# A decoder layer on one core: loops written out, value products in eight steps, and another order of TensorE's work in a chunk

## The chip, the core and the metric

One NeuronCore of a Trainium2 chip runs the kernel. The metric is the time of one execution on the device in microseconds (us). Each engine (TensorE or PE, VectorE or DVE, ScalarE or ACT, GpSimd or POOL, and SyncE or SP, which only issues DMAs here) has its own in-order instruction stream, and they meet through semaphores.

## The reference

One decoder layer over 64 sequences of 128 tokens, width 128, all in fp32:

```python
x = layernorm(x + self_attention(x))          # 16 heads of width 8
x = layernorm(x + cross_attention(x, ctx))    # ctx: 77 tokens of width 96
x = layernorm(x + experts(x))                 # 8 experts, 128 -> 512 -> 128
```

The self-attention is done twice with the same weights, in chunks of 16 neighbouring tokens and in chunks of 16 tokens that lie 3 apart, and the two outputs are added ahead of the projection `Wo`. The expert part computes, for each of the 8 experts, `down(silu(x W_gate) * (x W_up))` for all tokens and adds them up with weights `cw` per token and expert, which come from two softmaxes. The kernel folds `cw` into the input of the up product (`xs = x * cw`).

## The kernel before, in words

The 64 sequences are taken in 16 groups of T = 4, so that a group has 512 tokens. A group has two parts: attention (with cross-attention and router) and experts. The experts of group f run interleaved with the attention of group f + 1. The kernel starts with group 0's attention alone (in it the expert weights are loaded too, in 24 pieces, each split into a high and a low fp32r part by ACT and POOL), then come groups 1 to 15 in pairs of this kind, and at the end group 15's experts alone.

**Experts.** They are 32 chunks (8 experts times 4 chunks of 128 hidden columns). A product with fp32 precision is made of three fp32r matmuls of 128x512 (function `three`, L578 to L580: high by high, high by low, low by high). A chunk n has three products: gate(n) into a bank of `ring`, up(n) into another, and down(n - 3), which adds into `y_ps`. In between, ACT computes silu of the gate (L809), DVE multiplies it with the up product into `sh` (L1014), ACT rounds that to `hH` (L773), and POOL forms the rest `hL` (L1117). down(n) needs `hH` and `hL` of chunk n. Once per expert TensorE also transposes the scaled tokens `xs` (L411).

**The order of work.** Every engine's stream comes from `walk`: for n in 0 to 31 and for places 0, 1, 2 it first emits the experts' work of that chunk and place (`run_ffn`) and then the attention steps that the table `AT` puts there. `AT["PE"][("wo",)] = (14, 1)` means: on TensorE, step `wo` follows what chunk 14 has in place 1. On TensorE place 0 holds the gate product, place 1 the up product, place 2 the down product. In chunk 0 the down product of the previous group's chunk 29 stands ahead of the gate. Since every engine is in order, the table sets what stands behind what, while the semaphores set when it may run.

**Value products.** Step `av` (L509) multiplies the probabilities with the values: 544 small matmuls a group, of 64x32 weights and 10 to 16 columns, with one weight load each. They come in four steps (p, phase), each of which takes two sequences and 136 matmuls. From the second step on each waits on `av_done`, a semaphore that TensorE itself raises when the step before is complete. In the table two steps stand at (11, 2) and two at (13, 0). Step `oc` of ACT (L720) reads the result.

**Loops.** Groups 2 to 15 are one loop (`Fori`) on each engine, whose body is the stream of one group; SP's loop runs over 2 to 14. In it the values that the semaphores are compared with come from registers. L645 is the line of TensorE's loop. Groups 0 and 1 and the end are written out.

Of the kernel before, what the change touches and what calls it, by code (L numbers as in the profile page):

```python
# [34 lines left out]
P = 128  # L35
HEADS, HD = 16, 8
CHUNK, DIL = 16, 3
QUAD = 4
# [50 lines left out]
def atrous_half(r):  # L89
# [49 lines left out]
def build_decoder(nc, x, ctx, cst, WqT, WkT, WvT, WoT, bq, bk, bv, bo, Wxq, Wxk, Wxv, bxq, bxk, bxv,  # L139
# [13 lines left out]
    with ExitStack() as stack:  # L153
# [155 lines left out]
        def _(sp):  # L309
# [78 lines left out]
            with sp.Fori(2, G - 1) as i:  # L388
                walk("SP", no_ffn, run_att(i, before=i - 2))
# [7 lines left out]
        def _(pe):  # L397
# [16 lines left out]
            def run_att(g, first=False):  # L414
# [15 lines left out]
                def step(name, args):  # L430
# [51 lines left out]
                    elif name == "av":  # L482

                        p, phase = args
                        t = pair[PAIR["av"]]
                        if phase == 0:
                            pe.wait_ge(pt_ready, 2 * g + p + 1)
                        if p or phase:
                            pe.wait_ge(av_done, 3 * g + 2 * p + phase)
                        if p == 0 and phase == 0:  # L490
                            pe.wait_ge(vloc_in, 16 * LOC_DMAS * (g + 1))
                            pe.wait_ge(vatr_in, 16 * ATR_DMAS * (g + 1))
                            pe.wait_ge(s_ready, 3 * g + 2)
                        pe.sem_inc(av_open, 1)
                        for b in range(2 * p, 2 * p + 2):
                            local = [(phase, j, BLK * j + CHUNK * phase, 1, CHUNK) for j in range(NLOC)]
                            s = 1 - phase
                            far = [(s, NLOC + r, r + DIL * CHUNK * s, DIL, CHUNK) for r in range(DIL)]
                            for j, r, half in PARTS:
                                if half == s:  # L500
                                    far.append((s, j, DIL * BLK + r, DIL, len(atrous_half(r))))
                            for n in range(max(len(local), len(far))):
                                for x in range(QUAD):
                                    for bank, blocks in ((0, local), (1, far)):
                                        if n < len(blocks):
                                            s, j, at, step_, k = blocks[n]
                                            rows = slice(CHUNK * QUAD * s, CHUNK * QUAD * (s + 1))
                                            at += b * P
                                            ins = nc_pe.matmul(  # L509
                                                t[BLK * x:BLK * (x + 1), bank, at:at + step_ * (k - 1) + 1:step_],  # L510
                                                Vcol[rows, b, j, x], Pt[rows, b, j, x // 2, x % 2, 0:k],
                                                start=True, stop=True)
                        ins.then_inc(pair_done[PAIR["av"]] if p and phase else av_done, 1)
# [81 lines left out]
            def run_ffn(f, before, after):  # L595

                def chunk(n, place):
# [19 lines left out]
                    elif place == 1:  # L617
                        if c == 0:
# [10 lines left out]
                        if n == 4:  # L629
                            pe.wait_ge(r3_ready, f)  # L630
                            down(f, 0)
                    else:
                        if n < 2 and before is not None:
                            down(before, NCH - 2 + n)
                        elif n >= 4:
                            down(f, n - 3)
# [536 lines left out]
```

## Time and profile before

| what | value |
|---|---|
| median of 3 runs | 1716.54 us (1716.38 to 1716.70) |
| the profiled execution's own time | 1724.91 us |
| its span | 1723.1 us |
| mean granted TensorE clock | 0.943 |
| PE busy | 1576.3 us, 91% |
| POOL busy | 1119.9 us, 65% |
| ACT busy | 1055.2 us, 61% |
| DVE busy | 855.1 us, 50% |
| the 16 DMA engines, in the mean | 9% |

The page lists busy time of each engine, the chain of waits that ended last, the costliest groups of instructions and the DMA queues. "PE" is the matmul, "PEld" the weight load that overlaps it. The end of a matmul is modelled: two matmuls of 512 columns start 0.23 us apart and are each shown as 0.39 us long, so that times between starts are what counts. "Idle before" names what released the engine; "issue" means that the profile shows nothing that it waited for.

### The profile page before, as it was taken

Reading aid. Unit: us, or ns where it says so; the run is one execution under the profiler, and the core shown is the slowest. Engines: PE = TensorE matmul, PEld = TensorE weight load, DVE = VectorE, ACT = ScalarE, POOL = GpSimd, SP = SyncE. Lnnn points to the kernel's source line nnn. Section 1 sums busy time; section 2 is a strip of 40 time slices with the busy share of each in tenths; the row PEclk is TensorE's granted clock in tenths of the full one; section 3 lists DMA queues with packets and bytes.
Section 4 is the critical chain, followed back from the end, with each engine's and each line's share of the span. In section 5 each row is a group of like instructions: output and inputs, shape, how many; then the busy total and the mean of one; then the engine's idle time right before and its main releaser. Section 6 shows DMA issues by size and latency. Waiting matters only on the chain.

```text
span 1723.1 us, 46659 instructions
## 1 busy us (share of the span) xinstructions
PE 1576.3 (91%) x17414; PEld 1285.3 (75%) x17414; DVE 855.1 (50%) x1738; ACT 1055.2 (61%) x1892; POOL 1119.9 (65%) x972
## 2 busy tenths in 40 slices
PE   3488999999999999999999999999999999999997
PEld 2367878777777877777777777877777777777876
DVE  4244545645546554554645455553554645455543
ACT  2355757657576765657657575765657656575764
POOL 5555767747567685766757566684756757566675
PEclk8579999989999999999999998998999999999999
DMA  4310010101001010010101001010010101001000
GB/s 118 84 32 3 18 24 1 40 2 27 15 1 40 1 40 2 22 20 1 40 2 29 13 10 32 1 40 2 23 19 1 40 2 31 11 4 29 0 7 6
DMA packets 123805, 36.07 MB, mean 21 GB/s; under 512 B 85746, under 2 KB 121588, under 8 KB 123636
## 3 DMA queue, kind: packets, MB, share of 16 engines
q1 hardware_dynamic: 122400, 32.97, 8.4%
q8 instruction: 156, 2.56, 0.6%
q10 hardware_dynamic: 1236, 0.44, 0.1%
q14 instruction: 13, 0.11, 0.0%
HBM read 21.80 MB, written 11.57 MB: 19 GB/s over the span
## 4 chain that ended last, share of the span: by engine, by line
PE 75%; issue 11%; POOL 10%; ACT 1%; DVE 1%; ACTq 0%; POOLq 0%; DMA 0%; DVEq 0%
PE ring L578 12%; PE ring L580 11%; PE ring L579 11%; POOL hL L1117 7%; PE pair L509 6%; PE y_ps L578 6%; PE pair L418 5%; PE y_ps L580 5%; PE y_ps L579 5%; PE ring L411 3%; POOL xs L1112 1%; PE pair L520 1%; PE pair L427 1%; PE pair L518 1%; PE pair L557 1%
## 5 line engine op out<-in xcount | busy, mean ns | idle before, releaser
L1117 POOL TENSOR_TENSOR hL<-sh,hH 128x512 fp32r<-128x512 f32 x512 | 655.9, 1290 | 439.2 <-ACT hH L773 439.1
L1014 DVE TENSOR_TENSOR sh<-sh,ring 128x512 f32<-128x512 f32 x512 | 350.8, 685 | 477.8 <-PE ring L580 323.9
L809 ACT ACTIVATE sh<-ring 128x512 f32<-128x512 f32 x512 | 306.9, 599 | 352.4 <-PE ring L580 318.5
L773 ACT CAST hH<-sh 128x512 fp32r<-128x512 f32 x512 | 314.9, 615 | 0.4 <-DVE sh L1014 0.4
L578 PE MATMUL y_ps<-hH,wH 128*128 128x512 f32 x512 | 218.8, 427 | 27.8 <-POOL hL L1117 27.8
L578 PE MATMUL ring<-x2H,wH 128*128 128x512 f32 x512 | 220.3, 430 | 2.1 <-DVE x2L L990 2.1
L578 PE MATMUL ring<-xsH,wH 128*128 128x512 f32 x512 | 220.1, 430 | 0.0
L580 PE MATMUL ring<-xsH,wL 128*128 128x512 f32 x512 | 206.5, 403 | 1.3 <-issue 1.3
L579 PE MATMUL ring<-xsL,wH 128*128 128x512 f32 x512 | 206.2, 403 | 0.0
L579 PE MATMUL ring<-x2L,wH 128*128 128x512 f32 x512 | 204.7, 400 | 0.0
L580 PE MATMUL ring<-x2H,wL 128*128 128x512 f32 x512 | 204.6, 400 | 0.0
L580 PE MATMUL y_ps<-hH,wL 128*128 128x512 f32 x512 | 201.9, 394 | 0.0
L579 PE MATMUL y_ps<-hL,wH 128*128 128x512 f32 x512 | 201.7, 394 | 0.0
L509 PE MATMUL pair<-late,Vst 64*32 64x16 f32 (+2 forms) x8704 | 107.7, 216 | 66.8 <-issue 61.9
L509 PEld LDWEIGHTS pair<-late,Vst 64*32 64x32 f32 x8704 | 99.3, 145 | 83.7 <-issue 83.7
L578 PEld LDWEIGHTS y_ps<-hH,wH 128*128 128x128 f32 x512 | 98.8, 193 | 58.5 <-issue 37.2
L1112 POOL TENSOR_TENSOR xs<-x,cw 128x512 f32<-128x512 f32 x128 | 134.5, 1050 | 11.7 <-DVE cw L979 7.0
L985 DVE TENSOR_TENSOR xsL<-ring,xsH 128x512 fp32r<-128x512 f32 x112 | 76.4, 682 | 106.3 <-ACT xsH L779 106.3
L578 PEld LDWEIGHTS ring<-xsH,wH 128*128 128x128 f32 x512 | 98.9, 193 | 28.8 <-DVE sh L1014 5.8
L1058 POOL TENSOR_TENSOR qo<-qv,cs 128x1024 f32<-128x1024 f32 x64 | 119.9, 1894 | 0.0
L580 PEld LDWEIGHTS ring<-xsH,wL 128*128 128x128 f32 x512 | 99.6, 195 | 24.7 <-issue 2.0
L578 PEld LDWEIGHTS ring<-x2H,wH 128*128 128x128 f32 x512 | 98.2, 192 | 23.4 <-issue 2.5
(143 smaller groups left out, 2478.5 us busy)
## 6 DMA issues: line engine op xcount, KB each, us to landing
x_in<-in_x SPq DMA_DIRECT2D x16, 256.0 KB, 3.0
v_loc<-vS SPq DMA_DIRECT2D x64, 64.0 KB, 1.8
Vst<-v_loc SPq DMA_DIRECT2D x128, 32.0 KB, 1.9
out<-yo SPq DMA_DIRECT2D x16, 256.0 KB, 2.3
v_atr<-vS SPq DMA_DIRECT2D x48, 64.0 KB, 2.0
Vst<-v_loc SPq DMA_DIRECT2D x192, 8.0 KB, 1.7
Vst<-v_atr SPq DMA_DIRECT2D x128, 24.0 KB, 1.8
sh<-in_w_gate SPq DMA_DIRECT2D x8, 256.0 KB, 4.2
```

Of the source, the lines that this page charges most:

```text
L418: ins = nc_pe.matmul(bank[BLK * 2 * s:BLK * 2 * (s + 1)], q[s], keys(Kq[:, :, b, :], j, s), start=True, stop=True)
L509: ins = nc_pe.matmul(t[BLK * x:BLK * (x + 1), bank, at:at + step_ * (k - 1) + 1:step_], Vcol[rows, b, j, x], Pt[rows, b, j, x // 2, x % 2, ...
L578: nc_pe.matmul(dst, wH[(slice(None), *w)][:, a:a + P], rh, start=start, stop=False)
L579: nc_pe.matmul(dst, wH[(slice(None), *w)][:, a:a + P], rl, start=False, stop=False)
L580: return nc_pe.matmul(dst, wL[(slice(None), *w)][:, a:a + P], rh, start=False, stop=stop)
L773: sc.copy(hH[:, n % 4, :], sh[:, n % 4, :]).then_inc(hH_ready, 1)
L809: sc.activation(sh[:, n % 4, :], ring[GATE_BANK[n % FC]][:, :], ACT.Silu).then_inc(silu_ready, 1)
L985: ve.tensor_tensor(xsL[:, e % 2, :], bank, xsH[:, e % 2, :].bitcast(F32), ALU.subtract)\
L1014: ve.tensor_tensor(sh[:, n % 4, :], sh[:, n % 4, :], ring[UP_BANK[n % FC]][:, :], ALU.mult)\
L1058: po.tensor_tensor(Qbd[:, b % 2], Qr[:, b, 0:SBLK].rearrange("p j (s k) -> p (j s) k", s=WIN) .unsqueeze(2).broadcast_to([P, n, QUAD, CHUNK]),
L1112: po.tensor_tensor(xs[:, :, :], x2[:, :, :], cw[:, :, e:e + 1].broadcast_to([P, T, P]), ALU.mult)\
L1117: po.tensor_tensor(hL[:, n % 4, :], sh[:, n % 4, :], hH[:, n % 4, :].bitcast(F32), ALU.subtract)\
```

## The change

1. The loops over groups 2 to 15 (2 to 14 on SP) become Python loops, so that every engine's stream is written out to the end, on all five engines.
2. The four steps of the value products become eight: (p, phase, h), each with one sequence (b = 2p + h) and 68 matmuls. The matmuls and their order within a step are the same. `av_done` now counts all of them, and a step waits on it only where h is 0 (three waits a group, as before).
3. On TensorE the down product moves from place 2 to place 1 of a chunk, and the up product (with the transposes that stood behind it) from place 1 to place 2. The transposes of `xs` stay last in the chunk, now behind up.
4. The table `AT` is new for all five engines.

```diff
 AT = {
-    "PE": {("xt",): (0, 0), ("qk",): (1, 0), ("vn",): (2, 0), ("sc_last",): (2, 1), ("sc", 0): (4, 1),
-        ("sc", 1): (4, 1), ("sc", 2): (6, 1), ("sc", 3): (6, 1), ("av", 0, 0): (11, 2), ("av", 0, 1): (11, 2),
-        ("av", 1, 0): (13, 0), ("av", 1, 1): (13, 0), ("kv",): (13, 1), ("wo",): (14, 1), ("x1t",): (18, 2),
-        ("qx",): (19, 1), ("sx",): (20, 0), ("pt",): (21, 2), ("ax",): (22, 1), ("x2t",): (25, 2), ("rt",): (27, 0),
-        ("xs0",): (31, 1)},
-    "ACT": {("xt",): (0, 0), ("kp",): (0, 0), ("qk",): (1, 2), ("vn",): (2, 0), ("exps", 0): (5, 1),
-        ("exps", 1): (10, 1), ("oc",): (12, 0), ("kv",): (15, 0), ("ln1",): (17, 1), ("x1t",): (18, 1),
-        ("qx",): (18, 1), ("ex",): (20, 0), ("pt",): (21, 0), ("ln2",): (24, 1), ("x2t",): (26, 0),
-        ("cw",): (27, 0), ("xs0",): (31, 1)},
-    "DVE": {("qk",): (0, 1), ("k2",): (1, 2), ("sc_last",): (3, 2), ("sm", 0): (5, 0), ("rs", 0): (5, 1),
-        ("sm", 1): (7, 1), ("tr", 0): (10, 1), ("rs", 1): (11, 0), ("tr", 1): (11, 2), ("ot",): (13, 1),
-        ("wo",): (14, 1), ("sx",): (19, 2), ("pt",): (21, 0), ("ax",): (22, 1), ("rt",): (26, 2), ("cw2",): (27, 2),
-        ("xs0",): (31, 1)},
-    "POOL": {("xt",): (0, 1), ("qe_last",): (1, 2), ("qe", 0): (2, 0), ("qe", 1): (2, 0), ("qe", 2): (4, 0),
-        ("qe", 3): (4, 1), ("nm", 0): (5, 2), ("nm", 1): (10, 1), ("pow1",): (14, 1), ("x1t",): (16, 0),
-        ("pow2",): (23, 1), ("xs0",): (28, 1), ("xs1",): (30, 2)},
-    "SP": {("xl",): (0, 1), ("vs",): (1, 1), ("vd", "L", 0): (1, 1), ("vd", "L", 1): (4, 1), ("vd", "A", 0): (7, 1),
-        ("vd", "A", 1): (7, 1), ("st",): (16, 2)}}
+    "PE": {("xt",): (0, 0), ("qk",): (1, 0), ("vn",): (1, 2), ("sc_last",): (3, 0), ("sc", 0): (3, 0),
+        ("sc", 1): (4, 2), ("sc", 2): (7, 2), ("sc", 3): (7, 2), ("av", 0, 0, 0): (11, 1), ("av", 0, 0, 1): (11, 1),
+        ("av", 0, 1, 0): (12, 0), ("av", 0, 1, 1): (12, 0), ("av", 1, 0, 0): (13, 0), ("av", 1, 0, 1): (14, 0),
+        ("av", 1, 1, 0): (14, 1), ("av", 1, 1, 1): (14, 1), ("kv",): (14, 2), ("wo",): (14, 2), ("x1t",): (18, 2),
+        ("qx",): (19, 1), ("sx",): (20, 0), ("pt",): (21, 1), ("ax",): (22, 2), ("x2t",): (25, 2), ("rt",): (27, 0),
+        ("xs0",): (30, 2)},
+    "ACT": {("kp",): (0, 0), ("xt",): (0, 0), ("qk",): (1, 0), ("vn",): (1, 1), ("exps", 0): (6, 2),
+        ("exps", 1): (10, 0), ("oc",): (13, 2), ("kv",): (15, 0), ("ln1",): (17, 1), ("x1t",): (18, 1),
+        ("qx",): (19, 2), ("ex",): (20, 2), ("pt",): (21, 1), ("ln2",): (24, 1), ("x2t",): (26, 1),
+        ("cw",): (27, 2), ("xs0",): (30, 1)},
+    "DVE": {("qk",): (0, 1), ("k2",): (1, 2), ("sc_last",): (4, 0), ("sm", 0): (5, 0), ("rs", 0): (7, 0),
+        ("sm", 1): (8, 0), ("tr", 0): (10, 0), ("rs", 1): (11, 0), ("tr", 1): (11, 1), ("ot",): (13, 2),
+        ("wo",): (14, 2), ("sx",): (19, 1), ("pt",): (21, 2), ("ax",): (23, 0), ("rt",): (27, 0), ("cw2",): (27, 2),
+        ("xs0",): (30, 2)},
+    "POOL": {("xt",): (0, 1), ("qe_last",): (1, 2), ("qe", 0): (2, 1), ("qe", 1): (2, 1), ("qe", 2): (5, 0),
+        ("qe", 3): (6, 1), ("nm", 0): (8, 2), ("nm", 1): (10, 0), ("pow1",): (15, 0), ("x1t",): (20, 1),
+        ("pow2",): (23, 2), ("xs0",): (28, 0), ("xs1",): (30, 2)},
+    "SP": {("xl",): (0, 0), ("vs",): (0, 1), ("vd", "L", 0): (1, 2), ("vd", "L", 1): (5, 1), ("vd", "A", 0): (7, 0),
+        ("vd", "A", 1): (8, 0), ("st",): (23, 2)}}
...
-            with sp.Fori(2, G - 1) as i:
+            for i in range(2, G - 1):
...
-                        p, phase = args
+                        p, phase, h = args
                         t = pair[PAIR["av"]]
-                        if phase == 0:
+                        if phase == 0 and h == 0:
                             pe.wait_ge(pt_ready, 2 * g + p + 1)
-                        if p or phase:
-                            pe.wait_ge(av_done, 3 * g + 2 * p + phase)
+                        if h == 0 and (p or phase):
+                            pe.wait_ge(av_done, 7 * g + 4 * p + 2 * phase)
...
-                        for b in range(2 * p, 2 * p + 2):
+                        b = 2 * p + h
...
-                        ins.then_inc(pair_done[PAIR["av"]] if p and phase else av_done, 1)
+                        ins.then_inc(pair_done[PAIR["av"]] if p and phase and h else av_done, 1)
...
                     elif place == 1:
+                        if n < 2 and before is not None:
+                            down(before, NCH - 2 + n)
+                        elif n >= 4:
+                            if n == 4:
+                                pe.wait_ge(r3_ready, f)
+                                down(f, 0)
+                            down(f, n - 3)
+                    else:
                         if c == 0:
                             pe.wait_ge(xsH_ready, E * f + e + 1)
...
                         if n == 2 and before is not None:
                             transpose_y(before)
-                        if n == 4:
-                            pe.wait_ge(r3_ready, f)
-                            down(f, 0)
-                    else:
-                        if n < 2 and before is not None:
-                            down(before, NCH - 2 + n)
-                        elif n >= 4:
-                            down(f, n - 3)
                         if c == 1 and e + 1 < E:
...
-            with pe.Fori(2, G) as i:
+            for i in range(2, G):
                 walk("PE", run_ffn(i - 1, i - 2, i), run_att(i))
```

## Rows read from the trace of the kernel before

**Rows 1.** The page: busy time (us, share, instructions), the instruction queue, the chain by engine.
```profile
PE 1576.3 (91%) x17414; PEld 1285.3 (75%) x17414; DVE 855.1 (50%) x1738; ACT 1055.2 (61%) x1892; POOL 1119.9 (65%) x972
...
q8 instruction: 156, 2.56, 0.6%
...
PE 75%; issue 11%; POOL 10%; ACT 1%; DVE 1%; ACTq 0%; POOLq 0%; DMA 0%; DVEq 0%
```

**Rows 2.** Timeline of PE (start us, us, instruction): expert products in a row.
```profile
581.54 0.39 PE L578 MATMUL y_ps<-hH,wH 128*128 128x512 f32 x1
...
583.81 0.39 PE L579 MATMUL y_ps<-hL,wH 128*128 128x512 f32 x1
```

**Rows 3.** Timeline of PE at the end of one loop pass.
```profile
508.58 0.40 PE L580 MATMUL y_ps<-hH,wL 128*128 128x512 f32 x1
510.73 0.48 PE L578 MATMUL y_ps<-hH,wH 128*128 128x512 f32 x1 [1.75 <-POOL hL L1117]
```

**Rows 4.** Line L645, the loop's branch on PE's queue (ns min/median/max, first and last start).
```profile
L645 PEldq COMPARE_BRANCH  x14: 76/3486/3845, 299.4 to 1637.4; - x14
```

**Rows 5.** Timeline of PE through the value products of one group.
```profile
546.95 0.39 PE L580 MATMUL y_ps<-hH,wL 128*128 128x512 f32 x1
547.27 2.52 PE L509 MATMUL pair<-late,Vst 64*32 64x16 f32 x192
551.23 1.03 PE L509 MATMUL pair<-late,Vst 64*32 64x16 f32 x80 [1.45 <-issue]
552.19 0.79 PE L578 MATMUL ring<-x2H,wH 128*128 128x512 f32 x1
...
554.90 0.39 PE L578 MATMUL y_ps<-hH,wH 128*128 128x512 f32 x1
...
556.38 2.15 PE L509 MATMUL pair<-late,Vst 64*32 64x16 f32 x160
559.66 1.32 PE L509 MATMUL pair<-late,Vst 64*32 64x16 f32 x112 [1.13 <-issue]
560.91 0.50 PE L578 MATMUL ring<-xsH,wH 128*128 128x512 f32 x1
561.24 0.40 PE L579 MATMUL ring<-xsL,wH 128*128 128x512 f32 x1
```

**Rows 6.** Timeline of PE, value products of another group, where step 2 follows step 1.
```profile
339.96 1.66 PE L509 MATMUL pair<-late,Vst 64*32 64x16 f32 x144
341.77 0.70 PE L509 MATMUL pair<-late,Vst 64*32 64x16 f32 x48 [0.15 <-PE pair L509]
```

**Rows 7.** Timeline of PE in group 0, where nothing stands between the value products.
```profile
45.75 1.68 PE L509 MATMUL pair<-late,Vst 64*32 64x16 f32 x144 [9.91 <-issue]
...
50.59 1.76 PE L509 MATMUL pair<-late,Vst 64*32 64x16 f32 x127 [2.55 <-issue]
54.80 1.40 PE L509 MATMUL pair<-late,Vst 64*32 64x16 f32 x113 [2.45 <-issue]
```

**Rows 8.** DMA queues from 546 to 561 us (packets, MB, share).
```profile
q8 instruction: 4, 0.07, 1.8%
```

**Rows 9.** The same from 569 to 599 us.
```profile
q8 instruction: 1, 0.02, 0.3%
```

**Rows 10.** Windows: length, busy of PE, PEld, DVE, ACT, POOL, granted clock, DMA, GB/s.
```profile
547.20:552.10 4.90, 3.30 (x273) 3.07 (x272) 2.84 (x4) 2.71 (x4) 2.70 (x3) 0.93 0.01 3
552.10:554.90 2.80, 2.80 (x20) 2.21 (x12) 1.10 (x1) 1.02 (x2) 0.92 (x1) 0.51 0.03 6
...
290.00:395.00 105.00, 99.36 (x1089) 81.02 (x1089) 53.02 (x108) 65.43 (x117) 68.10 (x60) 0.93 0.08 17
...
498.00:598.00 100.00, 95.38 (x1088) 78.03 (x1087) 53.00 (x108) 65.44 (x117) 67.75 (x60) 0.98 0.08 18
```

**Rows 11.** Timelines of POOL and PE where a down product follows its `hL` most closely.
```profile
576.43 2.53 POOL L1117 TENSOR_TENSOR hL<-sh,hH 128x512 fp32r<-128x512 f32 x2 [0.24 <-ACT hH L773]
...
578.16 0.80 PE L578 MATMUL y_ps<-hH,wH 128*128 128x512 f32 x1
```

More of the change, by code:

```diff
@@ L482, in step @@
                     elif name == "av":
-                        p, phase = args
+                        p, phase, h = args
                         t = pair[PAIR["av"]]
-                        if phase == 0:
+                        if phase == 0 and h == 0:
                             pe.wait_ge(pt_ready, 2 * g + p + 1)
-                        if p or phase:
-                            pe.wait_ge(av_done, 3 * g + 2 * p + phase)
-                        if p == 0 and phase == 0:
+                        if h == 0 and (p or phase):
+                            pe.wait_ge(av_done, 7 * g + 4 * p + 2 * phase)
+                        if p == 0 and phase == 0 and h == 0:
                             pe.wait_ge(vloc_in, 16 * LOC_DMAS * (g + 1))
@@ L494, in step @@
                         pe.sem_inc(av_open, 1)
-                        for b in range(2 * p, 2 * p + 2):
[L496 to L512, printed above, removed]
@@ L513, in step @@
-                        ins.then_inc(pair_done[PAIR["av"]] if p and phase else av_done, 1)
+                        b = 2 * p + h
+                        local = [(phase, j, BLK * j + CHUNK * phase, 1, CHUNK) for j in range(NLOC)]
+                        s = 1 - phase
+                        far = [(s, NLOC + r, r + DIL * CHUNK * s, DIL, CHUNK) for r in range(DIL)]
+                        for j, r, half in PARTS:
+                            if half == s:
+                                far.append((s, j, DIL * BLK + r, DIL, len(atrous_half(r))))
@@ new lines, in step @@
+                        for n in range(max(len(local), len(far))):
+                            for x in range(QUAD):
+                                for bank, blocks in ((0, local), (1, far)):
+                                    if n < len(blocks):
+                                        s, j, at, step_, k = blocks[n]
+                                        rows = slice(CHUNK * QUAD * s, CHUNK * QUAD * (s + 1))
+                                        at += b * P
+                                        ins = nc_pe.matmul(
+                                            t[BLK * x:BLK * (x + 1), bank, at:at + step_ * (k - 1) + 1:step_],
+                                            Vcol[rows, b, j, x], Pt[rows, b, j, x // 2, x % 2, 0:k],
+                                            start=True, stop=True)
@@ L828, in _ @@
             walk("ACT", run_ffn(0, None, 1), run_att(1))
-            with act.Fori(2, G) as i:
+            for i in range(2, G):
                 walk("ACT", run_ffn(i - 1, i - 2, i), run_att(i))
@@ L1026, in _ @@
             links[0] = 0
-            with dve.Fori(2, G) as i:
+            for i in range(2, G):
                 links[0] = 0
@@ L1143, in _ @@
             walk("POOL", run_ffn(0, None, 1), run_att(1))
-            with pool.Fori(2, G) as i:
+            for i in range(2, G):
                 walk("POOL", run_ffn(i - 1, i - 2, i), run_att(i))
```

## The prediction

> **What bounds the kernel now.** I read the page first. PE is busy for 91% of the span, and the chain that ended last is PE for 75% and "issue" for another 11% [rows 1]. So the time is TensorE's stream, and what can be gained is what makes that stream longer than its matmuls need. Times between starts tell that (the modelled ends overlap): eleven expert products start within 2.27 us, 0.227 us each [rows 2], so a chunk's nine take 2.04 us and a group's 288 take 65.4 us. A group takes 102.7 us in the mean (190 to 1628 us is 14 groups; rows 10 show the longest and a shortest, 105 and 100 us). The reader should look for TensorE time beyond that at three places.
>
> First, the end of a loop pass. The last product ahead of it starts at 508.58, the next at 510.73 [rows 3]: 2.15 us in place of 0.23, so 1.92 us lost. The timeline names POOL's `hL` as releaser, but that product needs chunk 29's `hL`, two POOL steps earlier than the one which ended then. L645 shows the branch of PE's queue: median 3.49 us, the shortest (the exit) 0.08 us [rows 4]. So 13 branches cost 3.5 us of the sequencer, part of it hidden by matmuls that were already queued.
>
> Second, the value products. They run 192 at a time, then PE stands idle for "issue", and again after 160 [rows 5]. In group 0, with nothing in between, 127 of them run and then comes a pause, again and again, 4.2 us from one restart to the next [rows 7]. 127 products with 127 loads are about 256 instructions. The instruction queue moved 4 blocks of some 16 KB in the 15 us around a group's value products and 1 in 30 us of expert products [rows 8, 9], 156 blocks for 34,828 loads and matmuls in all [rows 1]. So TensorE eats a block of 256 instructions faster than the next one comes.
>
> Third, the clock. It reads 0.93 through the first batch with its pause and 0.51 behind it [rows 10]: full level, then half (1.2 GHz), after a stretch in which PE was busy for 3.30 of 4.90 us. The six expert products behind it take 2.71 us, from 552.19 to 554.90 [rows 5], in place of 1.36.
>
> **The change part by part**, against the profiled execution's own 1724.9 us (it lies 8.4 us over the median, which I subtract at the end).
>
> (1) Loops written out. 13 branches times 1.92 us: 25 us less. The branches differ by some 0.35 us from the median (up to 3.85 [rows 4]), so the bounds are 13 x 1.57 = 20 and 13 x 2.27 = 30. What is late next there is `hL` of chunk 29, which I expect to be ready within that gap. The written-out streams of ACT, DVE and POOL (1892, 1738 and 972 instructions [rows 1]) now fetch too. I cost that at nothing: PE's own block changes amid expert products show no pause, and these engines need a block in about 100 us. If the cover were missing, each block would hold its engine for up to 3.5 us; that is at least 18 blocks, up to 63 us.
>
> (2) Value products in pieces. The 544 take 5.5 to 6.3 us a group if nothing stops them (144 in 1.66 us of modelled time [rows 6]). Before: 272 + 272, with about 3.0 us of pauses (1.45 + 1.13 us idle and the modelled tails, 0.2 us each) [rows 5]. After: 136 at (11,1), 136 at (12,0), 68 at (13,0), 68 at (14,0), 136 at (14,1), with 2, 3, 3 and 1 products of 0.68 us between. Entered at a block's very start, the first batch pauses 1.9 to 2.2 us, the second 0.6 to 0.9, the last about 1.4: 4 us. The block's phase now drifts from group to group, so I take 1.7 us, a gain of 1.3 us a group. Bounds: 3.0 (no pause left) and -1.0 (always the bad phase).
>
> (3) The clock. The group of 105.0 us had a mean clock of 0.93, that of 100.0 us 0.98 [rows 10]: 14.7 and 4.0 us at half, so 5.0 us of time for 10.7 us, 0.47 us per us; the six products above say (2.71 - 1.36) / 2.8 = 0.48. The 14 groups average 0.965, 7.2 us at half: 3.4 us a group. After the change no batch is longer than 1.4 to 1.6 us plus a pause, and expert products stand behind each. I take 2.5 us of the 3.4. Bounds: 3.4, and -2.5, if the clock were down from the first batch to the last (27 expert products between them, each 0.22 us longer, is 5.9 us).
>
> (4) Waits on TensorE itself. Where step 2 followed step 1, `av_done` cost 0.35 us (144 products from 339.96, the next at 341.77, 1.81 us for what runs in 1.46) [rows 6]. Both such places now have expert products ahead of the wait: 0.7 us less, at most; at least 0.
>
> (5) Switching. Into a batch: 546.95 to 547.27, 0.32 for 0.23 us. Out of it: about 0.1 us to 560.91, and 0.33 for 0.23 at the next [rows 5]. That is 0.3 us a batch; three batches more cost 1.0 us. Bounds 0.5 and 1.2.
>
> (6) Down ahead of up. It removes and adds no instruction. down(n - 3) is due 0.68 us earlier in its chunk. The row with the least slack has `hL` done at 576.43 + 2.53, less the second one of the pair: 577.7, and the product at 578.16 [rows 11]: 0.4 us. With 0.68 us less that is a wait of 0.26 us; a second and a third chunk per group come near it. TensorE is in order, so up(n) and the attention steps queue behind it. I take 0.4 us a group, bounds 0 and 8 (below). The later up product also makes the multiply, `hH` and `hL` later, but `hH` stands behind the next silu in ACT's stream anyway.
>
> (7) New places on ACT, DVE, POOL and SP. The work is the same: 53, 65 and 68 us of a group of 100 [rows 10]. What is moved later on POOL (two `qe`, a norm, 1.3 to 2.2 us each) still has three chunks to (11,1); SP's value DMAs end at (8,0), and SP never waits for the experts. In group 0 these moves decide when the first value product starts (45.75, after 9.91 us of idleness [rows 7]); up to three POOL steps of 1.27 us [rows 11] stand ahead or no longer ahead of it, so 0 with bounds of 4 us either way.
>
> The sum for a group: 1.3 + 2.5 + 0.7 - 1.0 - 0.4 = 3.1 us less, in 15 groups 46.5. With the 25 of (1): 71.5. 1724.9 - 71.5 - 8.4 = 1645 us.
>
> One rule speaks against term (2): the Trainium skill, "Runtime: NRT & Kernel Launch", section "Instruction fetch mechanics", says that crossing a block boundary is mostly hidden, since the sequencer needs about 20 cycles an instruction and dispatches more slowly than blocks arrive. By that the pauses would not be fetches and would stay with the products, wherever these stand. The trace disagrees: 144 products with their loads in 1.66 us are 5.8 ns an instruction [rows 6]. If the rule held, the sum would be that of the first rival below.
>
> **The rivals.**
>
> - Pauses stay (7%): each batch is stopped by something that goes with the number of value products. For: the profile says only "issue". Against: the count of 127 and the blocks. (2) becomes 0: 1645 + 15 x 1.3 = 1664 us.
> - Pauses and low clock both stay (10%): five batches within 12 us leave PE as thin as before. For: the clock fell with PE busy for two thirds of a stretch. Against: from 556.38 to 560.91 PE was as thin, and behind that stretch 560.91 to 561.24 is full pace [rows 5]. Left are 25 us and, per group, 0.7 - 1.0 - 0.4: 1724.9 - 25 + 10 - 8.4 = 1702 us.
> - Everything goes (12%): 3.0 + 3.4 + 0.7 - 1.0 = 6.1 a group, 92 and 25: 1600 us.
> - Slower (5%): down waits for `hL` in each chunk. Its price is the 0.26 us of (6) in all 32 chunks, 8.3 us a group and 125 in all: 1770 us. It decides from 4.8 us a group, 0.15 us a chunk. For: POOL has 68 us of work in 100 and steps of 2 us among those of 1.3. Against: only a few chunks of a group come below 0.7 us of slack.
> - The forecast (64%), on its own 1622 to 1668 us. 2% are left for no change.
>
> **How the numbers follow.** The range takes the forecast, the stay of the pauses, half of the best case and a part of the third way: 1612 to 1695 us. Faster by over 0.2% (what a measurement of this kernel can tell, 3.4 us): 0.93, all cases but the last two; within it 0.02; slower 0.05.
>
> **What would show it.** Right: no gap between the products of chunks 28 and 29, and no branches; groups of 97 us; a granted clock of 0.98 or more from 200 us on; "issue" ahead of L509 at half of before; five batches of value products per group, with pauses that differ from group to group. Wrong: waits of L578 on `hL` many times a group (6); clock segments at half in most groups (3); pauses in fixed places after the same count (2); idle time of ACT or DVE for "issue" every 100 us (1).

## The result, and the profile after

The kernel with the change took 1643.18 us (median of 4 runs, 1641.44 to 1645.11), the kernel before on the same chip 1716.46 us (1713.88 to 1716.7). The ratio is 0.9571 with a 95% interval of 0.9556 to 0.9585: 73 us less. The forecast was 1645 us. The execution that was profiled took 1641.44 us, with a span of 1639.7 us and a mean granted clock of 0.970 (before 0.943).

First the page of after: busy time of the engines, the two queues that carry instructions, and the chain by engine. It answers to [rows 1].

```profile
PE 1547.6 (94%) x17414; PEld 1254.7 (77%) x17414; DVE 886.4 (54%) x1738; ACT 1065.6 (65%) x1892; POOL 1123.3 (69%) x972
...
q8 instruction: 140, 2.29, 0.5%
...
q14 instruction: 58, 0.48, 0.1%
...
PE 92%; issue 3%; ACT 2%; POOL 2%; DVE 1%; ACTq 0%; DMA 0%; POOLq 0%; DVEq 0%
```

"issue" fell from 11% of the chain to 3%, and POOL from 10% to 2%: POOL's share before was for the most part `hL` (7%): the profile names it as what ended the wait at the loop's end, so that the chain runs back over POOL's work from there. TensorE's instruction queue moved 16 blocks less (140 for 156). A second instruction queue carries 58 blocks now (13 before): the other engines' written-out streams.

The waits of PE tell most of it, and since what lies ahead of group 1 and behind group 15 is nearly unchanged, I take the 14 groups in between: 190 to 1628 us before, 186 to 1541 us after. The columns are the waiting instruction, what it waited for, us in total, times, longest. Before:

```profile
PE pair L509 <- issue: 42.0, 28, 1.9
PE y_ps L578 <- POOL hL L1117: 25.8, 13, 2.4
PE pair L509 <- PE pair L509: 0.9, 6, 0.2
```

After (every line of the changed kernel is one further down: L510 is the value products, L579 to L581 the expert matmuls, L1118 `hL`):

```profile
PE pair L510 <- issue: 13.8, 17, 1.6
PE y_ps L593 <- ACT yo L791: 3.7, 14, 0.3
PE ring L579 <- ACT sh L810: 1.2, 1, 1.2
PE ring L581 <- issue: 0.8, 1, 0.8
```

The 13 waits on `hL` were the 13 branches, and all are gone; not one other wait on `hL` has come in these groups. The pauses amid value products fell from 3.0 us a group to 1.0 us (of idle time; between starts 3.4 and 1.3). A wait is new that I had not foreseen: the transposes of the output (L593) wait for ACT's copy `yo` once in each group.

The same stretches as windows, which answer to [rows 10] (us, busy of PE, PEld, DVE, ACT, POOL, granted clock, DMA share, GB/s), before and then after:

```profile
190.00:1628.00 1438.00, 1366.05 (x15233) 1115.95 (x15232) 742.00 (x1512) 916.25 (x1638) 953.13 (x827) 0.96 0.08 18
```

```profile
186.00:1541.00 1355.00, 1335.10 (x15233) 1084.23 (x15232) 771.48 (x1513) 925.93 (x1638) 956.22 (x827) 1.00 0.09 19
```

The same 15,233 matmuls take 83.0 us less; the two spans differ by 83.4. A group went from 102.7 to 96.8 us, and half clock from 7.8 us a group to 0.7 (added up from the clock's segments of the trace; 11 of 14 groups of after have none).

A timeline of PE in after, where the loop's end was [rows 3] (start us, us, engine, instruction):

```profile
509.63 0.39 PE L581 MATMUL y_ps<-hH,wL 128*128 128x512 f32 x1
509.85 0.39 PE L579 MATMUL ring<-xsH,wH 128*128 128x512 f32 x1
```

and through the value products of two groups. One has no pause above 0.4 us, the other is the worst of the 14; they answer to [rows 5]:

```profile
715.18 1.72 PE L510 MATMUL pair<-late,Vst 64*32 64x16 f32 x144
716.83 0.50 PE L579 MATMUL ring<-xsH,wH 128*128 128x512 f32 x1
...
718.41 1.89 PE L510 MATMUL pair<-late,Vst 64*32 64x16 f32 x128
720.24 0.50 PE L579 MATMUL y_ps<-hH,wH 128*128 128x512 f32 x1
```

```profile
810.55 1.38 PE L510 MATMUL pair<-late,Vst 64*32 64x16 f32 x110
813.50 0.56 PE L510 MATMUL pair<-late,Vst 64*32 64x16 f32 x34 [1.57 <-issue]
814.00 0.50 PE L579 MATMUL ring<-xsH,wH 128*128 128x512 f32 x1
...
815.58 1.09 PE L510 MATMUL pair<-late,Vst 64*32 64x16 f32 x87
817.43 0.64 PE L510 MATMUL pair<-late,Vst 64*32 64x16 f32 x41 [0.76 <-issue]
```

The reader is to see that the same 144 products in a row run through in one group and stop after 110 in another, and that in the second case the next batch stops too. From group to group the place at which the second batch stops moves on by 27 products: 26, 53 and 80 in groups 1 to 3, then 6, 33, 60 and 87 in groups 5 to 8. In group 4, between them, the stop is in the first batch.

### The profile page after: what moved, and what is told of

The parts are those of the page before. It is cut to its first block, busy times and chain, and to the rows that moved or that the text cites. A ratio compares the mean times of both kernels' runs of the same rounds, so it can differ in the third digit from the quotient of the medians.

```text
span 1639.7 us, 43450 instructions
## 1 busy us (share of the span) xinstructions
PE 1547.6 (94%) x17414; PEld 1254.7 (77%) x17414; DVE 886.4 (54%) x1738; ACT 1065.6 (65%) x1892; POOL 1123.3 (69%) x972
## 3 DMA queue, kind: packets, MB, share of 16 engines
q8 instruction: 140, 2.29, 0.5%
## 4 chain that ended last, share of the span: by engine, by line
PE 92%; issue 3%; ACT 2%; POOL 2%; DVE 1%; ACTq 0%; DMA 0%; POOLq 0%; DVEq 0%
PE ring L579 15%; PE ring L581 14%; PE ring L580 14%; PE y_ps L579 8%; PE y_ps L581 7%; PE y_ps L580 7%; PE pair L510 6%; PE pair L419 5%; PE ring L412 3%; PE pair L428 1%; PE pair L558 1%; PE pair L521 1%; PE pair L528 1%; PE pair L450 1%; PE pair L540 1%
## 5 line engine op out<-in xcount | busy, mean ns | idle before, releaser
L1118 POOL TENSOR_TENSOR hL<-sh,hH 128x512 fp32r<-128x512 f32 x512 | 659.4, 1293 | 399.7 <-ACT hH L774 398.9
L579 PE MATMUL ring<-x2H,wH 128*128 128x512 f32 x512 | 221.7, 433 | 3.0 <-DVE x2L L991 2.1
L579 PE MATMUL y_ps<-hH,wH 128*128 128x512 f32 x512 | 215.9, 422 | 3.9 <-POOL hL L1118 3.9
L579 PE MATMUL ring<-xsH,wH 128*128 128x512 f32 x512 | 214.6, 419 | 1.2 <-ACT sh L810 1.2
L581 PE MATMUL ring<-xsH,wL 128*128 128x512 f32 x512 | 202.0, 395 | 0.8 <-issue 0.8
L581 PE MATMUL ring<-x2H,wL 128*128 128x512 f32 x512 | 202.1, 395 | 0.0
L580 PE MATMUL ring<-xsL,wH 128*128 128x512 f32 x512 | 201.3, 393 | 0.0
L580 PE MATMUL ring<-x2L,wH 128*128 128x512 f32 x512 | 201.3, 393 | 0.0
L581 PE MATMUL y_ps<-hH,wL 128*128 128x512 f32 x512 | 200.8, 392 | 0.0
L510 PEld LDWEIGHTS pair<-late,Vst 64*32 64x32 f32 x8704 | 102.4, 146 | 57.8 <-issue 57.4
L510 PE MATMUL pair<-late,Vst 64*32 64x16 f32 (+2 forms) x8704 | 112.1, 214 | 26.9 <-issue 26.0
L579 PEld LDWEIGHTS y_ps<-hH,wH 128*128 128x128 f32 x512 | 96.2, 188 | 27.3 <-issue 8.2
L579 PEld LDWEIGHTS ring<-x2H,wH 128*128 128x128 f32 x512 | 97.2, 190 | 24.9 <-DVE sh L1015 5.5
L579 PEld LDWEIGHTS ring<-xsH,wH 128*128 128x128 f32 x512 | 96.5, 188 | 25.7 <-issue 3.8
L581 PEld LDWEIGHTS ring<-xsH,wL 128*128 128x128 f32 x512 | 97.0, 189 | 23.2 <-issue 1.2
L580 PEld LDWEIGHTS ring<-xsL,wH 128*128 128x128 f32 x512 | 96.9, 189 | 22.1 <-issue 3.8
```

The lines of the kernel that those rows point to most:

```text
L510: ins = nc_pe.matmul(t[BLK * x:BLK * (x + 1), bank, at:at + step_ * (k - 1) + 1:step_], Vcol[rows, b, j, x], Pt[rows, b, j, x // 2, x % 2, ...
L579: nc_pe.matmul(dst, wH[(slice(None), *w)][:, a:a + P], rh, start=start, stop=False)
L580: nc_pe.matmul(dst, wH[(slice(None), *w)][:, a:a + P], rl, start=False, stop=False)
L581: return nc_pe.matmul(dst, wL[(slice(None), *w)][:, a:a + P], rh, start=False, stop=stop)
L1118: po.tensor_tensor(hL[:, n % 4, :], sh[:, n % 4, :], hH[:, n % 4, :].bitcast(F32), ALU.subtract)\
```

## The experiments

Each kernel was timed against the kernel before on its own chip. The first four shared one chip (before 1731.09 us there), the next four another (1730.58), the last four a third (1723.37), so ratios are what can be compared across them. "A group" is the mean over groups 2 to 15 of the profiled execution: its length, the time at half clock, and the pauses between starts of value products (those on `av_done` among them, 0.7 us where the steps are paired). Before has 102.7, 7.8 and 4.1 us, after 96.8, 0.7 and 1.3. Before was profiled on the chip of the result and on that of the last four alone, so on the chips of e1 to e8 its own groups are not known. The value products stand on L508 in e5, e6, e9, e10 and e11, and on L514 in e8.

**e1: only the loops written out.** The kernel before, with this edit on all five engines:

```diff
-            with pe.Fori(2, G) as i:
+            for i in range(2, G):
```

> The kernel before with its five loops written out and nothing else changed (part 1 of the change alone). My theory: 13 branches of TensorE's sequencer go, 1.92 us of lost product time each, so 25 us less, about 1691 us. The value products stay in two batches; their pauses stay about 3 to 4 us a group, but now stop at other places from group to group, because the blocks of 256 instructions no longer start at the same product; the clock still falls to half in most groups. Rival A (the pauses go with the count of value products, not with blocks): they stay at product 192 of the first and 160 of the second batch. Rival B (the other engines' written-out streams stall at their block changes): 1700 us or more, and idle time for issue on ACT or DVE in each group.

1716.28 us, ratio 0.9892 (0.9865 to 0.9919). A group: 102.1, 9.3 and 5.3 us. The branches went, but pauses grew. PE's timeline of e1 in one group (L509 as before):

```profile
645.68 1.66 PE L509 MATMUL pair<-late,Vst 64*32 64x16 f32 x144
647.50 0.70 PE L509 MATMUL pair<-late,Vst 64*32 64x16 f32 x49
649.90 1.03 PE L509 MATMUL pair<-late,Vst 64*32 64x16 f32 x79 [1.70 <-issue]
656.13 2.19 PE L509 MATMUL pair<-late,Vst 64*32 64x16 f32 x163
660.22 1.32 PE L509 MATMUL pair<-late,Vst 64*32 64x16 f32 x109 [1.90 <-issue]
```

Before, the second batch stopped after 160 in each group [rows 5]. Here it stops after 163 in this group and after 29 products more in each next one, with no change to the value products at all. So the stops belong to places in the instruction stream and not to counts of products: the rival "pauses stay" fell here. The loop had pinned the stream's places, and not to bad ones: where a block ends between the 111th and the 140th product of a batch, e1 has three stops in a group (7 groups of 14, 5.4 to 7.3 us of pauses), which before never happened in these groups. They also tell how long a block is. The first batch of one of them:

```profile
847.90 1.42 PE L509 MATMUL pair<-late,Vst 64*32 64x16 f32 x123
851.34 0.45 PE L509 MATMUL pair<-late,Vst 64*32 64x11 f32 x21 [2.02 <-issue]
851.95 1.26 PE L509 MATMUL pair<-late,Vst 64*32 64x16 f32 x107 [0.15 <-PE pair L509]
855.36 0.42 PE L509 MATMUL pair<-late,Vst 64*32 64x16 f32 x21 [2.15 <-issue]
```

The stops are at 123 and, 21 + 107 products on, at 251. In each of the seven groups the two stops of one batch are 128 products apart, which with their loads are 256 instructions. By the ratio part 1 alone is worth 19 us and not 25.

**e2: everything but the loops written out** (the reverse of that edit, made on the kernel after).

> The changed kernel with the five loops put back (parts 2 to 4 of the change without part 1). My theory: the branch costs TensorE some 1.9 us each again, 25 us, so about 1668 us; the pauses are the same in each group. Rival (register work in all engines' streams costs more than the branch): 1675 us or more, with the extra time in waits of TensorE on ACT, DVE or POOL.

1715.44 us, ratio 0.9898 (0.988 to 0.9915). A group: 101.9, 3.9 and 2.6 us. So each half of the change alone brings about 1%, and both together 4.3%: they are not a sum. The branch of PE in e2 (count; ns min/median/max, first and last start), and the timeline over one of them:

```profile
L646 PEldq COMPARE_BRANCH  x14: 83/3582/3788, 291.0 to 1621.4; - x14
```

```profile
703.70 0.40 PE L581 MATMUL ring<-xsH,wL 128*128 128x512 f32 x1
705.99 0.72 PE L579 MATMUL y_ps<-hH,wH 128*128 128x512 f32 x1 [1.89 <-POOL hL L1118]
706.51 0.63 PE L580 MATMUL y_ps<-hL,wH 128*128 128x512 f32 x1
706.94 0.63 PE L581 MATMUL y_ps<-hH,wL 128*128 128x512 f32 x1
```

2.29 us between starts in place of 0.23, and behind it matmuls at 0.43 us from start to start, which is half clock (0.63 us each for 0.39). In this group the branch cost its 2.06 us and then a low clock as well, but that was so behind 3 of the 13 branches only. The expected 1668 us took the loop at 25 us; in this stream it costs more than twice that: 57 to 65 us by the ratios (0.9898 against after's 0.9571 and 0.9523), and 73 us against e4, which is after but for the order and ran on the same chip. In the profiles it is 5 us a group, of which 2.1 are the branch, 1.2 are pauses pinned to two bad places (product 40 of the second batch and 119 of the last, in each group), and most of the rest is the clock (3.2 us more at half).

**e4: after, with the old order gate, up, down.** The down product goes back from place 1 to place 2, up from place 2 to place 1.

> The changed kernel with TensorE's order in a chunk as before: gate, up, down, with the table of steps of the changed kernel. My theory: the order by itself moves little, since no wait of TensorE on hL or on the multiply was long in either trace: 1638 to 1650 us. Rival (down ahead of up gives ACT and DVE the time that kept TensorE waiting, and is a large part of the gain): 1660 us or more, with waits of the up product on the multiply or of the gate.

1642.43 us, ratio 0.9467 (0.9444 to 0.949); a group 97.2, 1.5 and 1.4 us. In us that is the time of after (1643 and 1647); by the ratio it is less than after's 0.9571 and 0.9523, with intervals apart. So nothing of the gain comes from the new order, and the old one may be a little better. The traces show where: from the first gate product of group 15's experts to the end, before, e1, e9 and e10, all with the old order, and e4 take 83.3 to 83.5 us (e11 83.9), the seven profiles with the new order 85.1 to 86.9. In after a down product waits there, and runs at half clock behind the wait. First PE's waits on `hL` from 1541 us to the end (before 2.1 us in 3), then the longest:

```profile
PE y_ps L579 <- POOL hL L1118: 3.9, 4, 2.1
```

```profile
1567.05 0.77 PE L579 MATMUL y_ps<-hH,wH 128*128 128x512 f32 x1 [2.07 <-POOL hL L1118]
```

**e5: after, with the value products in two places.** All else of the change stays.

```diff
-        ("av", 0, 0, 0): (11, 1), ("av", 0, 0, 1): (11, 1),
-        ("av", 0, 1, 0): (12, 0), ("av", 0, 1, 1): (12, 0), ("av", 1, 0, 0): (13, 0), ("av", 1, 0, 1): (14, 0),
-        ("av", 1, 1, 0): (14, 1), ("av", 1, 1, 1): (14, 1),
+        # all four of p = 0: (12, 0); all four of p = 1: (14, 1)
```

> The changed kernel with its eight value product steps put together in two batches of 272 again, at (12,0) and (14,1); loops written out, order gate, down, up. My theory: per group the pauses grow from 1.4 to about 3.4 us, the two waits on av_done cost 0.7 us again, the clock is at half for some 7 us again (3 us lost), and three batches' switching is saved (0.9 us): 4 to 4.6 us a group, so 1703 to 1712 us. Rival (the gain of the split comes from the new places of the steps): 1665 us or less, with pauses and clock as in the changed kernel.

1722.4 us (10 runs), ratio 0.9952 (0.9931 to 0.9973). A group: 102.4, 9.5 and 4.9 us. This is the largest effect of the study: with the pieces put together again 66 to 74 us of the gain are gone by the ratios, and 80 us against e4 on the same chip. The waits of e5 in its 14 middle groups, to be held against after's 13.8 us, 17 times:

```profile
PE pair L508 <- issue: 51.1, 33, 2.6
PE y_ps L591 <- ACT yo L789: 3.7, 14, 0.3
PE pair L508 <- PE pair L508: 1.1, 7, 0.2
```

and its window (granted clock third from the end):

```profile
192.00:1625.00 1433.00, 1373.97 (x15229) 1123.84 (x15229) 770.43 (x1512) 923.96 (x1638) 953.63 (x827) 0.95 0.08 18
```

The new table and the new order are in e5 and not in e1, and their groups are alike: without the pieces the table brings nothing. As a whole e5 is even slower than e1 (0.9952 against 0.9892); 3.6 us of the 8.8 between their profiles are in the last stretch, where e4 has just shown the new order's price.

**after, again, beside e6 to e8.**

> The changed kernel once more, on the chip that the next three run on, so that they are compared with it: 1640 to 1660 us, 0.95 to 0.957 of the kernel before.

1646.7 us, ratio 0.9523 (0.95 to 0.9546). A group: 97.3, 1.7 and 1.5 us.

**e6: eight places for the eight pieces**, each with one to two expert products between.

```diff
+        # av: (11, 1) (11, 2) (12, 0) (12, 2) (13, 0) (13, 2) (14, 0) (14, 1)
```

> The changed kernel with its eight value product steps at eight places, (11,1), (11,2), (12,0), (12,2), (13,0), (13,2), (14,0), (14,1), so that no batch has more than 68 products. My theory: a batch of 136 instructions with at least 0.68 us of expert products behind it is eaten no faster than blocks of 256 come, so the pauses (1.4 us a group in the changed kernel) go to under 0.5 and the clock stays full; three more batches cost 0.9 us of switching. Sum about 0.4 us a group less: 5 to 10 us under the changed kernel. Rival (switching is dearer than it looks, since each batch empties the array): 5 us or more above the changed kernel with pauses gone all the same.

1641.68 us, ratio 0.9499 (0.9477 to 0.952). A group: 96.8, 0.0 and 0.7 us. Its waits in the middle groups:

```profile
PE pair L508 <- issue: 4.7, 12, 0.9
PE y_ps L591 <- ACT yo L789: 3.7, 14, 0.3
```

No half clock is left in these groups, and 9 us less of pauses. Three more batches pay three more times for switching (about 0.34 us each, 14 us in 14 groups), so that much of what is gained goes again: 5 us under after, the intervals overlap.

**e7: loops on ACT, DVE, POOL and SP, TensorE written out.**

> The changed kernel with the loops put back on ACT, DVE, POOL and SP, and only TensorE's written out. My theory: the loops of the other engines cost nothing, since their bodies stay within reach and their work is not on the path: within 4 us of the changed kernel. Rival (the branch and the register work of the other engines are part of what the looped version lost): 10 us or more above it, with waits of TensorE on those engines near the end of a group.

1648.99 us, ratio 0.9528 (0.9511 to 0.9545), equal to after's 0.9523. The second instruction queue is back at 13 blocks. So all that the loops cost was on TensorE, and what the other engines fetch costs nothing that can be measured (the intervals are 0.2% wide to either side), as the prediction had it.

**e8: e2 with its stream of TensorE shifted.** Some empty semaphore instructions stand ahead of everything else on TensorE, far from the loop:

```diff
+            pe.sem_inc(pe_pad, 1)
+            for _ in range(205):
+                pe.wait_ge(pe_pad, 1)
```

> The changed kernel with all five loops put back, as in the run e2_looped, and with some 206 empty semaphore instructions ahead of everything else in TensorE's stream, which do no work and run while the parameters are on their way. They only shift where the blocks of 256 instructions begin in the loop's body. My theory: the pauses of e2_looped (2.6 us a group, behind product 40 of the second batch and 119 of the last) move by some 103 products, to a phase in which the written-out kernel paused 0.2 to 0.5 us; that and less time at half clock take 1.5 to 3 us off each of 14 groups, 20 to 40 us in all: 1675 to 1695 us where e2_looped had 1715. Rival (pauses belong to the number of value products and not to blocks): pauses at the same products and the time of e2_looped, within 4 us.

1718.48 us, ratio 0.9927 (0.9905 to 0.995), where 1675 to 1695 us were expected. What the shift should show, it shows. The value products of one group in e2 and then in e8:

```profile
744.02 1.72 PE L510 MATMUL pair<-late,Vst 64*32 64x16 f32 x144
747.26 0.65 PE L510 MATMUL pair<-late,Vst 64*32 64x16 f32 x40
748.14 1.08 PE L510 MATMUL pair<-late,Vst 64*32 64x16 f32 x88 [0.24 <-issue]
```

```profile
748.45 1.65 PE L514 MATMUL pair<-late,Vst 64*32 64x16 f32 x140
751.49 0.29 PE L514 MATMUL pair<-late,Vst 64*32 64x10 f32 x4 [1.39 <-issue]
753.70 1.41 PE L514 MATMUL pair<-late,Vst 64*32 64x16 f32 x116
755.55 0.33 PE L514 MATMUL pair<-late,Vst 64*32 64x16 f32 x12 [0.44 <-issue]
```

The stop moved from the 184th product (40 of the second batch) to the 140th, in all 14 groups. In instructions those are 44 products and six expert matmuls, each with its load: 100. The page says how many the edit had really added, the first line for e2, the second for e8:

```profile
span 1710.4 us, 46738 instructions
```

```profile
span 1716.5 us, 46841 instructions
```

103 more (the 206 statements gave half as many instructions). A stop that moves by 100 instructions when 103 are put far ahead of it belongs to an address in the stream: the blocks of the instruction queue are shown here, and not only argued. The time did not follow the pauses, which fell from 2.6 to 2.0 us a group, because half clock rose from 3.9 to 6.8. It stands at two places. In e2 3.2 us a group came behind the last batch and 0.7 behind the branch (3 of 13 branches). In e8 4.4 came behind the first batch, where the one stop now is, and 2.4 behind the branch (10 of 13). The branch itself left the same gap, 2.5 us from start to start in the mean of both, so what makes half clock follow it in one stream and not in the other is not known. The clock undid what the pauses gave (a group: 102.1 us), and group 0 took 4 us more as well.

**Before, again, beside e9 to e11.**

> The kernel before, profiled on a second chip, where its median was 14 us above that on the first. My theory: the same instructions with more time at half clock and longer pauses in the value products (a mean clock of about 0.937 instead of 0.943, some 20 us more at half clock, about 10 us of time). Rival: longer branches or another engine.

One execution: 1722.73 us, clock 0.942; a group 102.7, 7.8 and 4.1 us, the same as in the first profile. I had expected a lower clock on the slower chips, and this chip showed none.

**e9: parts 1 and 2 on the old table and the old order.** The loops are written out and the pieces stand in pairs at (11, 1), (12, 0), (13, 0) and (13, 1).

> The kernel before with its loops written out and the value products in eight steps, four batches of 136 at (11,1), (12,0), (13,0) and (13,1), the step kv one place later; everything else as before: the order gate, up, down and all other places of the table (parts 1 and 2 of the change without 3 and 4). My theory: pauses and clock make the gain, and a split in the old table brings them: within 10 us of the changed kernel, so 1640 to 1660 us. Rival (the new places and the new order are a good part of the gain): 1675 us or more, with waits of TensorE on other engines.

1679.11 us, ratio 0.9733 (0.9705 to 0.9762), where 1640 to 1660 us were expected. A group: 99.6, 4.9 and 2.9 us. One group of it:

```profile
643.64 1.98 PE L508 MATMUL pair<-late,Vst 64*32 64x16 f32 x144
646.45 0.29 PE L508 MATMUL pair<-late,Vst 64*32 64x16 f32 x2
647.74 1.47 PE L508 MATMUL pair<-late,Vst 64*32 64x16 f32 x126 [1.00 <-issue]
```

The last two batches, 144 and 128 products, have one expert product between them, and the last one stopped in each of the 14 groups (1.1 to 2.2 us). After has batches of 72, 72 and 128 there, with three products and one between. Pauses are 1.6 us a group more than in after, 1.5 of it in these last batches, and half clock 4.2 us more. So what the new table adds to the pieces lies there: I read it as the room between them, two batches too close together acting like one large one. That the pieces themselves are smaller in after was not told apart from it.

**e10: e6 with the order of e4.**

> The changed kernel with both edits that came out no slower: TensorE's order gate, up, down as before, and the eight value product steps at eight places. My theory: the two add up, 5 to 8 us under the changed kernel: 1636 to 1642 us, 0.945 to 0.95 of the kernel before. Rival (the order did nothing and the difference of that run was chance): as e6_eight_batches, 0.95.

1640.61 us, ratio 0.9508 (0.9482 to 0.9535), a group 97.0, 0.2 and 0.7 us: no better than e6.

**e11: e10 with the output transposes one chunk later**, to take away the wait on ACT's `yo`.

```diff
-                        if n == 2 and before is not None:
+                        if n == 3 and before is not None:
                             transpose_y(before)
```

> As e10_order_eight, and the four transposes of the previous group's output stand one product later on TensorE (behind gate(3) and not behind up(2)), because they waited 0.3 to 0.4 us for ACT's copy in each of 15 groups. My theory: that wait goes, 4 to 6 us less than e10_order_eight. Rival (DVE's addition, which needs the transposes, then holds the multiply of chunk 3 and with it the next gate): no gain or up to 5 us more.

1645.96 us, ratio 0.9544 (0.9519 to 0.9568), 5 us over e10; no run of the one is among those of the other. PE's waits in the middle groups:

```profile
PE ring L577 <- DVE xsL L984: 8.3, 14, 0.6
PE pair L508 <- issue: 7.2, 13, 1.1
```

The wait on `yo` (3.7 us) is gone and one of 8.3 us on `xsL` stands in its place. I take it that DVE, in order, reads the transposed output first, so that later transposes make its next rounding late.

## Why the prediction was right, and where two errors met

The mechanisms were right and the forecast came out 2 us off. But its sum was 71.5 us, and the profiled executions differ by 83.5 us. I took off another 8.4 us at the end, because the profiled execution of before lay that far over the median. That offset was no constant: after's profiled execution lies 2 us under its median. So a sum too small by 12 us and an offset too large by 10 cancelled: that the number came so near is luck. How far a single execution lies from the median belongs to that execution and should not have been carried over.

Term by term, a group where nothing else is said:

(1) The branches: 25 us forecast. In the profiles the 25.8 us of idle time are gone, 28 us between starts (2.38 us from start to start in the mean of the 13, where 0.23 is usual). As a part alone it brought 19 (e1), because it also sets the pauses adrift: 1.2 us more of them a group. And left in, beside the pieces, it costs 57 to 73 (e2). The cover for the other engines' fetches was there, as argued (e7).

(2) The pauses: the step that was most off. Forecast 1.3 us, measured 3.4 less 1.3, thus 2.1 us (without `av_done`), 29 us in 14 groups in place of 18. Half of the error is before's side: I took 3.0 from one group [rows 5], and the mean over all is 3.4. The other half is after's: 1.3 in place of 1.7. The walk through blocks of 256 instructions was right down to the second stop behind a first one, and to the drift. It took the four steps as 136 products each; they are 144 and 128 in turn, as the stops on `av_done` show (after 144, 272 and 416 of the 544 in before's group 0), and the eight are 72, 72, 64, 64 and again. That moved nothing in the sum. The Trainium skill, "Runtime: NRT & Kernel Launch", section "Instruction fetch mechanics", has a block change mostly hidden, since instructions are dispatched more slowly than blocks arrive. It is not so here: PE stopped for "issue" at 28 value products of the middle groups of before and at 33 of e5's, up to 2.6 us each, and e8 moved the stop with the stream.

(3) The clock: forecast 2.5 us of 3.4. Half clock fell by 7.1 us a group, nearly all of it. The expert products and the attention steps outside the value products began about 2.7 us a group closer together (sum of the times from each start to the next, by kind of matmul, in both traces, with the branch and three entries of 0.2 us taken out). So a microsecond at half clock cost 0.38 here and not 0.47. Part of the reason is in the traces: of the 7.1 us, 1.0 lay over value products and their pauses, and in before these products start 10.1 ns apart at full clock and 10.4 at half. That takes a price of 0.5 to 0.43; the rest is open.

(4) `av_done`: 0.7 us, as forecast; no stop of 0.35 us is left in after.

(5) Switching: forecast 1.0 for three batches. Exit 0.13, its next product 0.11 and entry 0.10 are 0.34 a batch: 1.0. e6 confirms the size from the other side.

(6) Down ahead of up: forecast 0.4 for waits on `hL`, 6 us in 15 groups. There are none in the middle groups, where the least slack is 0.14 to 0.16 us, once a group. The price is at the end, where the prediction did not look: in group 15's experts, with no attention between the products, the waits on `hL` are 3.9 us in after (before 2.1) and the new order costs 2 to 3.5 us once, the larger sum where half clock follows the wait. So the rival "slower" had a real place, but a small effect.

(7) The new places were costed at nothing for themselves. The wait of L593 on `yo` is theirs, 0.44 us a group between starts, and stands as well in e4, e5 and e6. Group 0 took 89.5 us in both, the 4 us on either side were not needed. But the table was worth far more in one respect that I had put under (2): without its wide spacing loops and pieces together bring 2.7% (e9), with it 4.3 and 4.8% (after's two ratios).

Added up, 1.8 (the branches' idle time, over 14 groups) + 2.1 + 0.7 + 2.7 - 1.0 - 0.4, the last the wait on `yo`, is 5.9 us; measured were 5.9. With the branches taken between starts, as the other terms are, it is 6.1, so the terms are good to some 0.2 us. At the ends, the stretch up to group 1's end took 4 us less and the last one, with group 15's experts, 3.7 us more (mean clock 0.94 for 0.96), which is the price of the order in (6).

What stays open: before took 1716 us on one chip, 1731, 1731 and 1723 us on others, and after 1643 and 1647. The time of an execution of before goes with its mean clock where both are known (1723.6 us at 0.943, 1736.6 at 0.936), but why the one run has more half clock than the next, in the same program, no run here tells.

## What to carry to other kernels

Where an engine takes many short instructions in a row, count them against the blocks of its instruction queue, and split such a row so that each piece is shorter than a block and long instructions stand between; in e9, with pieces but little room behind them, most of the pauses came back. Weigh a loop's back edge and such stops together: a loop pins the stops to fixed places, good or bad, and writing it out averages over all places, so either edit alone can bring little and both together several times that. Take a term of a sum from the whole stretch, not from the one group that was read first, and don't carry one execution's distance from the median over to another kernel.

## What the runs showed of the hardware beyond that

- A back edge of TensorE's loop took 3.6 us of its sequencer in e2 (median), 2.3 us of it in the mean as a gap between matmuls (2.06 in the place shown). Half clock followed it at 3 of 13 passes in e2 (706.51 on is one), at 1 in before and at 10 in e8. The other four engines' loops cost nothing measurable (e7: 0.9528 against 0.9523).
- 128 products with their loads start within about 1.3 us (10.2 ns from start to start), while blocks of 256 instructions arrive 3.6 to 4.9 us apart (from one restart to the next, over all profiles): TensorE eats this kind of stream some three times faster than it comes.
- How much half clock follows does not go by the sum of the stops alone. One stop of 2.0 us near the end of the first batch (e8) had 4.4 us of half clock a group behind it; two or three shorter ones with more in all (e2, 2.6 us) had 3.2 us, behind the last of them.
